# Int8 feed-forward weights converted on ScalarE in pieces of 2048 instead of on GpSimd; ternary matrices handled in two pieces instead of four

### What does this kernel compute?

```python
# layer 0: every expert matrix is made ternary first (8 experts, 3 matrices each)
def weight_quant(w):
    scale = 1.0 / jnp.maximum(jnp.mean(jnp.abs(w)), EPS)
    return jnp.clip(jnp.round(w * scale), -1.0, 1.0) / scale
...
# layer 1: x is (4, 256, 512), w_gate and w_up (512, 2048), w_down (2048, 512), all int8
def _qmatmul(x, w_int8, scale):
    y = jnp.einsum('bsh,ho->bso', x, w_int8.astype(x.dtype))
    return y * scale
gate = jax.nn.silu(_qmatmul(x, w_gate, s_gate))
up = _qmatmul(x, w_up, s_up)
fuse = gate * up
return _qmatmul(fuse, w_down, s_down)
```

### Which lines change?

The three conversions of the int8 weights leave GpSimd. ScalarE makes them in 12 pieces of 128 x 2048: one behind the root and the store of each of the 8 tiles of the norm (gate, then up), and four in `int8_ffn` behind sigmoids 4 to 7 (down). The ternary matrices are worked in 2 pieces of 2048 columns instead of 4 of 1024, and the unused output of the magnitudes becomes int8 instead of bf16, so that it takes the same space.

```diff
 class Ternary:
-    CH, CW = 4, 1024
+    CH, CW = 2, 2048
@@ project_and_norm, GpSimd
                     nc.gpsimd.tensor_tensor(xb[:, t, :], c.X[:, t, :], bias, ALU.add).then_inc(biased, 1)
-                if ffw is not None:
-                    for m in range(2):
-                        pool.wait_ge(ffw.w_in[m], 16)
-                        nc.gpsimd.tensor_copy(ffw.W[:, m], ffw.Wi[:, m].bitcast(I8)).then_inc(ffw.cast, 1)
@@ project_and_norm, ScalarE
                 root_of(t)
                 if t >= lag and not last:
                     put(t - lag)
+                if ffw is not None:
+                    ffw.convert(act, t)
@@ class FfnWeights
     I = 2048
+    PIECES = 4
+    CW = DT * I // PIECES
...
+    def convert(self, act, x):
+        m, part = x // self.PIECES, slice(x % self.PIECES * self.CW, (x % self.PIECES + 1) * self.CW)
+        act.wait_ge(self.w_in[m], 16)
+        self.nc.scalar.copy(self.W[:, m, part], self.Wi[:, m].bitcast(I8)[:, part]).then_inc(self.cast, 1)
@@ int8_ffn
-        @block.gpsimd
-        def _(pool):
-            pool.wait_ge(ffw.w_in[2], 16)
-            nc.gpsimd.tensor_copy(W[2], ffw.Wi[:, 2].bitcast(I8)).then_inc(ffw.cast, 1)
...
                 if n == IT:
-                    pe.wait_ge(ffw.cast, 3)
+                    pe.wait_ge(ffw.cast, 3 * FfnWeights.PIECES)
...
                 if n >= 1:
                     upper(n - 1)
+                if 4 <= n < 4 + FfnWeights.PIECES:
+                    ffw.convert(act, 2 * FfnWeights.PIECES + n - 4)
@@ build_program
-        junk = early.enter_context(nc.sbuf_tensor("tw_junk", [P, Ternary.CW], BF16))
+        junk = early.enter_context(nc.sbuf_tensor("tw_junk", [P, Ternary.CW], I8))
```

More of the change, by code:

```diff
@@ L2326 @@
     I = 2048
+    PIECES = 4
+    CW = DT * I // PIECES
     def __init__(self, nc):
+        self.nc = nc
         self.st = ExitStack()
```

### What does the profiler show before the change?

The page is one execution under the profiler, slowest core; times in us unless marked ns, Lnnn a source line. Parts: engine busy times, 40 slices in busy tenths (PEclk is TensorE's granted clock), DMA queues, the critical chain, the costliest instruction groups (busy, mean ns, idle before and its releaser), DMA issues. The chain is left out here.

```text
span 2266.8 us, 27930 instructions
## 1 busy us (share of the span) xinstructions
PE 1729.4 (76%) x9206; PEld 873.5 (39%) x9206; DVE 1403.3 (62%) x2740; ACT 1130.3 (50%) x2003; POOL 281.2 (12%) x227
## 2 busy tenths in 40 slices
PE   8976687456666666746755589999997299986998
PEld 4543233223333333332322244545553144762444
DVE  2666488767777777554534577878875523227545
ACT  1786488357777777314533367666763411111311
POOL 1120033300000000120102331222201100004000
PEclk9988798755555555668978699999998699797999
DMA  7477678568898888464764366565642300010001
GB/s 302 160 252 253 215 263 272 129 127 164 162 158 165 159 164 152 123 254 99 187 145 112 99 143 132 101 138 105 142 87 55 131 0 0 1 69 6 1 1 38
DMA packets 541154, 298.25 MB, mean 132 GB/s; under 512 B 465888, under 2 KB 491360, under 8 KB 535776
## 3 DMA queue, kind: packets, MB, share of 16 engines
q1 hardware_dynamic: 535520, 277.65, 50.0%
q0 software_dynamic: 5504, 18.94, 2.8%
HBM read 136.72 MB, written 45.90 MB: 81 GB/s over the span
## 5 line engine op out<-in xcount | busy, mean ns | idle before, releaser
L1156 DVE TENSOR_REDUCE sm_half<-sm_M 128x1 f32<-128x1536 f32 x128 | 224.8, 1757 | 84.7 <-PE sm_M L1113 84.5
L1113 PE MATMUL sm_M<-room 96*128 96x512 bf16 x384 | 184.1, 617 | 120.6 <-ACT sm_count L1182 91.5
L1182 ACT ACTIVATE sm_count<-sm_M,sm_bias,sm_qs 128x1536 int16<-128x1536 f32 x128 | 207.6, 1622 | 0.0
L1182 ACT ACTIVATE sm_count<-sm_F,sm_bias,sm_qs 128x512 int16<-128x512 f32 x128 | 99.5, 777 | 132.7 <-DVE sm_bias L1168 131.2
L1774 PE MATMUL ca_bank<-ca_WH,ca_XH 128*128 128x512 bf16 x384 | 147.4, 384 | 12.2 <-DVE ca_G L1943 12.2
L1131 PEld LDWEIGHTS sm_O<-room,sm_codeT 128*128 128x128 f16 x2048 | 106.7, 112 | 111.3 <-issue 101.8
L1774 PE MATMUL ca_bank<-ca_WL,ca_XH 128*128 128x512 bf16 x384 | 147.4, 384 | 0.0
L1774 PE MATMUL ca_bank<-ca_WH,ca_XL 128*128 128x512 bf16 x384 | 146.9, 383 | 0.0
L1895 ACT ACTIVATE ca_e<-ca_bank,ca_bia,ca_rq 128x128 f32<-128x128 f32 (+3 forms) x128 | 78.7, 615 | 118.4 <-DVE ca_bia L1957 117.8
L1121 PE MATMUL sm_F<-room 96*128 96x512 bf16 x128 | 76.6, 598 | 60.2 <-ACT sm_count L1182 60.2
L2383 PE MATMUL ff_bank<-fw_X,fw_W 128*128 128x512 f16 x512 | 113.4, 385 | 0.0
(11 more groups left out here) (387 smaller groups left out, 3712.0 us busy)
## 6 DMA issues: line engine op xcount, KB each, us to landing
ternary<-room SPq DMA_DIRECT2D x24, 1024.0 KB, 5.0
room<-in_l0f_g SPq DMA_DIRECT2D x8, 2048.0 KB, 10.4
room<-in_l0f_u SPq DMA_DIRECT2D x8, 2048.0 KB, 9.8
room<-in_l0f_d SPq DMA_DIRECT2D x8, 2048.0 KB, 10.8
fx_TW<-ternary SPq DMA_DIRECT2D x4, 3072.0 KB, 10.4
fx_TW<-ternary POOLq DMA_DIRECT2D x24, 512.0 KB, 4.5
room<-key_parts SPq DMA_DIRECT2D x48, 128.0 KB, 3.0
slot_out<-ex_out SPq DMA_DIRECT2D x23, 256.0 KB, 2.3
```

What stands on the lines that cost most here:

```text
L1113: mm = nc.tensor.matmul(pM[:, u % 2, q * 512:(q + 1) * 512], QS[:, u * P:(u + 1) * P], keys(u, FEW + q * 512), start=True, stop=True)
L1156: nc.vector.tensor_reduce(half[:, u, 0:1], pM[:, u % 2, :], AX.X, ALU.max).then_inc(m_max, 1)
L1182: nc.scalar.activation(count[:, u % 3, part], src, ACT.Exp, bias=bias[:, u:u + 1], scale=qs[:, u:u + 1], accum_out=esum[:, n, u:u + 1]).th ...
```

### What were the times without the change?

| | before |
|---|---|
| median of 3 runs | 2269.61 us (2263.99 to 2270.43) |
| profiled execution: its time / its span | 2268.59 us / 2266.8 us |
| TensorE busy | 1729.4 us, 76% |
| VectorE busy | 1403.3 us, 62% |
| ScalarE busy | 1130.3 us, 50% |
| GpSimd busy | 281.2 us, 12% |
| mean granted TensorE clock | 0.803 |

### Did it help?

Faster: a run takes 1.6% less time than it did.

The changed kernel took 2232.95 us (median of 4 runs, 2227.22 to 2242.28), the kernel before 2268.09 us in the same number. The ratio is 0.9844 with a 95% interval of 0.9818 to 0.9870: about 35 us faster, 29 to 41 us by the interval. Six more runs of the changed kernel, further down, have a median of 2235.7 us.

The account below looks back on a forecast made before the run. Where int8 weights are converted, it took a VectorE held off by GpSimd as the bound. Savings of 19.2 us less some 1.2 leave 18; with 5 from the ternary pieces, 23 us: 2247 us, range 2238 to 2256.

Parts of the forecast that it names:

- Main cause: Norm ahead of the feed-forward and feed-forward start: GpSimd conversions hold VectorE off; removal saves 12.3 and 6.9, together 19.2 us.
- The price on ScalarE: Norm and feed-forward sigmoids: 12 pieces of about 2.1 us hide in ScalarE's waits, except some 1.2 us.
- The strongest rival: Norm and sigmoids: ScalarE paces them, 12 pieces cost 25 us against 19 to 22 saved; about 2274; slower 0.02.
- the ternary part: Ternary matrices in two pieces: about 0.5 us of ScalarE each, 12 us over 24, of which 5 us counted.
- TensorE is the limit in the first attention: First attention: TensorE sets the pace, so nothing comes of ScalarE's saving from the ternary pieces there.

### Why the gain came out larger than predicted

The forecast was 2247 us with a range of 2238 to 2256; the four runs gave 2232.95, and 2235.7 in six more. The main cause of the gain was seen, and one smaller term was counted at about half. Another part of the excess lies in no stage that can be named.

- Main cause: the int8 conversions on GpSimd had held VectorE, and are gone from there. One normalising operation lasted 15.26 us beside two conversions and lasts 1.19 now; a sum over 16 columns lasted 7.01 us beside the third and lasts 0.17. Forecast: 12.3 us less in the norm, 6.9 at the feed-forward's start. Measured in the traces: 12.4 and 6.8, together 19.2 on the way from the norm's first product to the feed-forward. Run alone, with the ternary matrices left in four pieces, this part gained 20 us (2249.25; interval of the ratio 0.9885 to 0.9940). That the hold is GpSimd's was shown by cutting: with the same conversions on GpSimd in pieces of 1.9 us, the sum of 16 columns fell from 7.01 to 1.89 us. The Trainium skill, "SBUF — State Buffer", section "SBUF: two separate sides", has GpSimd share a pair of ports with some of VectorE's operations, and whichever starts first holds the pair for its whole instruction. The trace agrees for that sum. For the normalising operation it shows more: the operation began 1.0 us ahead of the first of eight conversions, while the last addition on GpSimd ran, and was held through all eight (16.02 us).
- The price on ScalarE was put at 12 pieces of 2.1 us that hide, except 1.2 us in the last two tiles. A piece took 1.90 us, and the last two tiles cost 0.06: the way from the last product to the feed-forward was 12.27 us without the hold and is 12.33.
- The strongest rival, ScalarE pacing the norm, did not come about: the last products stand 3.87 us apart, before and after.
- The step that failed is the ternary part: handling each ternary matrix in two pieces instead of four was put at "about 0.5 us of ScalarE" for a matrix and "I count 5 us" on the path. The half microsecond is two reads of the accumulator and two starts, where a matrix has four starts fewer, two of magnitudes and two of signs. The magnitudes gave 0.66 us for a matrix and the signs 0.37, so ScalarE gained 1.03, 25 us over 24 matrices. A piece of 2048 is not twice one of 1024: twice 1.057 us is 2.11 and the piece took 1.91; for the signs it is 2.27 and 1.99. VectorE's scaling gained 0.2 us for each pair of pieces, which the sum left out. Up to the softmax the two-piece kernels are 9.3 us shorter than the four-piece ones (four traces each, 440 to 448 against 453 to 456).
- The two lengths of each operation give its slope: (1910 - 1057) / 1024 and (1992 - 1137) / 1024 are both 0.83 ns for a column, with 0.20 us for the start of a magnitude and 0.28 for a sign. The Trainium skill, "ScalarE: Activation LUTs", section "What ACT_TABLE_LOAD costs", gives 0.833 ns for an element and about 280 ns for an operation with a bias from memory; the signs here agree.
- That TensorE is the limit in the first attention, so that nothing comes of the change there, was right for its loop and wrong for its end. The loop takes 11.81 us for a step before and after (ScalarE's copies of the keys start at 111.69 and 123.50, then 111.85 and 123.66); what ScalarE saved it waited longer for TensorE (1.33 us, then 2.36). But behind the loop ScalarE's last magnitudes close the block: the norm's first product starts 0.3 us behind their end (143.63 and 143.93 before, 142.68 and 142.98 changed). This gave 1.5 us, and the norm behind it 2.3, the query quantiser 2.1, the key quantiser 3.4 (means of four traces each).
- The two parts do not simply add. With the conversions left on GpSimd, the ternary part gained 14 us in 24 runs, of which 4.7 lie in the norm of the conversions, where the same GpSimd code held VectorE for 4.3 and 5.0 us instead of 14.7. With the conversions gone that saving is gone too. So the traces account for 9.3 and 19.2, 28.5 us in all.
- Those 28.5 us lead to about 2241, inside the range. What carried the runs below it is not found. By the means of ten runs of the changed kernel and 29 of the one before the gain is 32 us, as by two traces of each; beside the 28.5, 3 us of it lie in the stages between the softmax and the norm, which nothing changed and which differ by 5 us between two traces of one kernel. The first four runs, at 35 us, and the six later ones, at 28 (intervals 29 to 41 and 19 to 38), both have room for 32.

Open: why VectorE loses at every end of a GpSimd instruction in the norm of the four-piece kernels (three traces) and wins in the two-piece ones (two traces), with the same code in that stage. One difference between the kinds was not tried: the tensor `asum`, allocated ahead of the stages' own tensors, has 4 columns for a matrix or 2, so these may lie at other addresses. What the gain of 9.3 us owes to ScalarE and what to VectorE was not tried either.

### What carries over to other kernels?

Look for an operation on VectorE that lasts many times its usual time and ends with an instruction on GpSimd: that time comes back when the GpSimd work moves to an engine with slack (19.2 us here); cutting the work into pieces on GpSimd gave back only 4.5 of it. When pieces are merged, price the larger piece from two lengths of the same operation in the profile, slope and start apart, on every engine that handles the pieces, and not as a multiple of the small one. And look at where a stage ends as well as at its loop: an engine that waits inside the loop can still be the one that closes the stage (1.5 us here). Before a stage's difference between two traces is explained, see how far two traces of the same kernel lie apart there (here 5 us in the middle of the kernel).

### What did the hardware show that was not expected?

- A VectorE operation that waits for GpSimd is not always let in when the GpSimd instruction ends: the normalising operation lasted 16.02 us through eight conversions of 1.89 us that followed one another, but a sum of 16 columns 1.89 us, behind the first of four. With the ternary matrices in two pieces the normalising operation got in between two conversions of 7.2 us and lasted 4.89.
- GpSimd's eight additions of the bias in the norm ahead of the feed-forward took 10.0 us in the kernels with four ternary pieces (10.01, 10.03, 10.02, 9.99) and 9.84 in those with two (9.85, 9.83, 9.84, 9.84), though their code is the same. The cause was not sought.
